# Row lists of a sparse expert layer: one-hot rows pick by pick with scalar comparisons, in place of 16 picks at once

## The chip, the cores and the metric

The kernel runs on one core of a Trainium2 chip. The core has TensorE (PE) for matrix products, VectorE (DVE), ScalarE (ACT) and GpSimd (POOL) for elementwise work, and SyncE (SP), which only issues DMAs. SBUF is the working memory with 128 partitions; PSUM receives PE's results. The metric is the device time of one execution in microseconds.

## The reference, cut to what matters

The program is one decoder layer on x of shape (16, 256, 128) in f32: a delta-rule attention with short and long convolutions, a cross attention, and a layer of eight experts of which each token takes its best two. The change touches the last part only:

```python
x = x + ffn(layernorm(x))            # 4096 tokens of 128

logits = xf @ gate_w                 # 4096 x 8
top_w, top_idx = jax.lax.top_k(logits, 2)
top_w = softmax(top_w)
combine = zeros((t, e)).at[arange(t)[:, None], top_idx].add(top_w)
h = gelu(einsum('td,edf->tef', xf, w1) + b1)
y = einsum('tef,efd->ted', h, w2) + b2
out = einsum('ted,te->td', y, combine)
```

## The kernel before

The program runs stage after stage: load and normalise, project, delta rule, convolutions, gate, a second norm, cross attention, and then `sparse_experts`, which is the last stage. Engines run their own instruction streams and meet only at semaphores; every stream here is written out by hand.

`sparse_experts` computes only the two chosen experts of each token. There are 4096 tokens and two picks of each, 8192 picks, held as `PICKS` = 64 columns on 128 partitions. Routing gives each pick a slot, so that the picks of one expert lie together and each expert's slots are padded to whole blocks of 128. There are `BLOCKS` = 71 blocks. A slot is cut into `part[:, 0]`, its block, and `part[:, 1]`, its lane within the block (lines 2438 to 2441).

The lists that say which token row stands in which slot are then made by matmuls (lines 2443 to 2454 on DVE, 2284 to 2291 on POOL, 2339 to 2343 on ACT, 2554 to 2562 on PE). For each of the 64 columns, PE multiplies a one-hot row of the lane (`in_lane`, 128 wide) with a one-hot row of the block (`in_block`, 71 wide) that carries a tag: once the token's partition number plus one (`tagged[..., 0, :]`, made by ACT with the scale `row_no`), once the number of the column (`tagged[..., 1, :]`, made by POOL with `pick_no`). The sum over all columns stands in the PSUM tile `listed`. The work goes in four chunks of `CHUNK` = 16 columns, with two buffers for each of `in_block`, `in_lane` and `tagged`. From the third chunk on an engine waits for `list_ready`, which PE raises when it has read the chunk of that buffer. PE waits for `row_tagged`, `pick_tagged` and `lanes_ready`.

In the DVE stream, `at_or_after` and `expert_int` (lines 2455 to 2460: the expert of each block) stand behind the last chunk, and `row_pad`, `row_sum`, `to_row` and `from_row` (lines 2464 to 2473) behind the wait for the finished lists. With `from_row` POOL begins to gather token rows by indirect DMA, and a loop over the 71 blocks follows: POOL gathers rows (line 2296), PE transposes them and multiplies with both weight matrices of the block's expert, ACT applies gelu, DVE splits and copies, POOL scatters the result to memory (line 2309). At the end the results of both picks of each token come back by DMA, are weighed and added to x, and x is stored.

Of the kernel before, what the change touches and what calls it, by code (L numbers as in the profile page):

```python
# [5 lines left out]
F32 = mybir.dt.float32  # L6
F16 = mybir.dt.float16
I32 = mybir.dt.int32
ALU = mybir.AluOpType
ACT = mybir.ActivationFunctionType  # L10
AX = mybir.AxisListType

P = 128
# [12 lines left out]
BLOCKS = (2 * B * L + E * (P - 1)) // P  # L26
# [2101 lines left out]
def sparse_experts(nc, g, w):  # L2128
# [6 lines left out]
    PICKS = 2 * TILES  # L2135
    XBUF, YBUF, HBUF, LEAD, TABLE = 8, 4, 3, 3, 8
    CHUNK = 16
    with ExitStack() as ctx:
        sb = lambda n, s, d: ctx.enter_context(nc.sbuf_tensor(n, s, d))
        sem = lambda n: g.semaphore(nc, n)  # L2140
# [31 lines left out]
        earlier = sb("fearlier", [P, E, E], F32)  # L2172
        lane = sb("flane", [P, P], F16)
        block_no = sb("fblock_no", [P, BLOCKS], F16)
        pick_no = sb("fpick_no", [P, PICKS], F16)
        row_no = sb("frow_no", [P, 1], F32)
        spare = sb("fspare", [P, BLOCKS], F32)
        blocks_int = sb("fblocks_int", [P, E], I32)
# [6 lines left out]
        slot = sb("fslot", [P, PICKS], F32)  # L2185
        slot_int = sb("fslot_int", [P, PICKS], I32)
        part_int = sb("fpart_int", [P, 2, PICKS], I32)
        part = sb("fpart", [P, 2, PICKS], F16)
        in_lane = sb("fin_lane", [P, 2, CHUNK, P], F16)
        in_block = sb("fin_block", [P, 2, CHUNK, BLOCKS], F32)  # L2190
        tagged = sb("ftagged", [P, 2, CHUNK, 2, BLOCKS], F16)
        at_or_after = sb("fat_or_after", [P, BLOCKS, E], F32)
        expert_sum = sb("fexpert_sum", [P, BLOCKS], F32)
# [21 lines left out]
        rows_high, rows_low, rows_stored = sem("ff_rows_high"), sem("ff_rows_low"), sem("ff_rows_stored")  # L2215
        turned, xt_ready, logits_ready = sem("ff_turned"), sem("ff_xt_ready"), sem("ff_logits_ready")
        gap_ready, exp_ready, chosen_ready, places_ready = sem("ff_gap_ready"), sem("ff_exp_ready"), sem("ff_chosen_ready"), sem("ff_places_ready")
        blocks_ready, lanes_ready, row_tagged, pick_tagged = sem("ff_blocks_ready"), sem("ff_lanes_ready"), sem("ff_row_tagged"), sem("ff_pick_tagged")
        list_ready, from_ready, to_ready, experts_ready = sem("ff_list_ready"), sem("ff_from_ready"), sem("ff_to_ready"), sem("ff_experts_ready")
        gathered = [sem(f"ff_gathered{n}") for n in range(XBUF)]  # L2220
        scattered = [sem(f"ff_scattered{n}") for n in range(YBUF)]
# [33 lines left out]
        @block.gpsimd  # L2255
        def _(pool):
            step = Chain(pool, pool_steps)
            for e in range(E):
                step(nc.gpsimd.memset(rank[:, e:e + 1], float(E - e)))
            step(nc.gpsimd.memset(chosen[:, TILES], 0.0))  # L2260
            step(nc.gpsimd.memset(below[:], 1.0))
            step(nc.gpsimd.memset(ones[:], 1.0))
            step(nc.gpsimd.memset(earlier[:], 1.0))
            step(nc.gpsimd.memset(b1h[:], 0.0))
            step(nc.gpsimd.memset(b2h[:], 0.0))
            step.settle()
            step(nc.gpsimd.affine_select(out=below[:], in_=below[:], compare_op=ALU.is_gt, fill=0.0, base=0,
                                         pattern=[[1, P]], channel_multiplier=-1))
            step(nc.gpsimd.affine_select(out=earlier[:], in_=earlier[:], compare_op=ALU.is_gt, fill=0.0, base=0,
                                         pattern=[[1, E], [-1, E]], channel_multiplier=0))  # L2270
            step(nc.gpsimd.iota(lane[:], [[1, P]], base=0, channel_multiplier=0, allow_small_or_imprecise_dtypes=True))
            step(nc.gpsimd.iota(block_no[:], [[1, BLOCKS]], base=0, channel_multiplier=0, allow_small_or_imprecise_dtypes=True))
            step(nc.gpsimd.iota(pick_no[:], [[1, PICKS]], base=0, channel_multiplier=0, allow_small_or_imprecise_dtypes=True))
            step(nc.gpsimd.iota(row_no[:], [[1, 1]], base=1, channel_multiplier=1, allow_small_or_imprecise_dtypes=True))
            step(nc.gpsimd.iota(spare[:], [[P, BLOCKS]], base=2 * TOKENS + 1, channel_multiplier=1, allow_small_or_imprecise_dtypes=True))
            step(nc.gpsimd.tensor_tensor(one_hot[:], g.ident[:, 0:E].unsqueeze(2).to_broadcast([P, E, P]),
                                         g.ident[:, C:C + E].unsqueeze(2).to_broadcast([P, E, P]), ALU.add))
            step.settle()
            pool.sem_inc(constants, 1)
            for i in range(GROUPS):  # L2280
                pool.wait_ge(rows_high, i + 1)
                nc.gpsimd.tensor_tensor(rows[:, group(i), 1], xn[:, group(i)], rows[:, group(i), 0],
                                        ALU.subtract).then_inc(rows_low, 1)
            for n in range(PICKS // CHUNK):
                at = slice(n * CHUNK, (n + 1) * CHUNK)
                pool.wait_ge(blocks_ready, n + 1)
                if n >= 2:
                    pool.wait_ge(list_ready, n - 1)
                nc.gpsimd.tensor_tensor(tagged[:, n % 2, :, 1], in_block[:, n % 2],
                                        pick_no[:, at].unsqueeze(2).to_broadcast([P, CHUNK, BLOCKS]),  # L2290
                                        ALU.mult).then_inc(pick_tagged, 1)

            def gather(b):
                if b >= XBUF:
                    pool.wait_ge(flipped, b - XBUF + 1)
                nc.gpsimd.indirect_dma_start(xg[:, b % XBUF], None, rows_store.ap(),  # L2296
                                             bass.IndirectOffsetOnAxis(from_row[:, b:b + 1], axis=0)
                                             ).then_inc(gathered[b % XBUF], 16)

            pool.wait_ge(rows_stored, 16 * GROUPS)  # L2300
            pool.wait_ge(from_ready, 1)
            for b in range(XBUF - 2):
                gather(b)
            pool.wait_ge(to_ready, 1)
            for b in range(BLOCKS):
                if b + XBUF - 2 < BLOCKS:
                    gather(b + XBUF - 2)
                pool.wait_ge(y_copied, b + 1)
                nc.gpsimd.indirect_dma_start(y_store.ap(), bass.IndirectOffsetOnAxis(to_row[:, b:b + 1], axis=0),  # L2309
                                             ys[:, b % YBUF], None).then_inc(scattered[b % YBUF], 16)  # L2310

        @block.scalar
        def _(act):
# [22 lines left out]
                nc.scalar.activation(rows[:, group(i), 0], xn[:, group(i)], ACT.Copy).then_inc(rows_high, 1)  # L2336
            act.wait_ge(gap_ready, 1)
            nc.scalar.activation(max2[:], max2[:], ACT.Exp).then_inc(exp_ready, 1)
            for n in range(PICKS // CHUNK):
                act.wait_ge(blocks_ready, n + 1)  # L2340
                if n >= 2:
                    act.wait_ge(list_ready, n - 1)
                nc.scalar.activation(tagged[:, n % 2, :, 0], in_block[:, n % 2], ACT.Copy, scale=row_no[:]).then_inc(row_tagged, 1)
            for b in range(BLOCKS):
                act.wait_ge(hidden_ready, b + 1)
                if b >= 2:
                    act.wait_ge(h_low, b - 1)
                nc.scalar.activation(h32[:, b % 2].rearrange("p c n -> p (c n)"), ph[b % HBUF][:], ACT.Gelu,  # L2348
                                     scale=1 / WS).then_inc(gelu_ready, 1)
# [5 lines left out]
            for n in range(4):  # L2355
                act.wait_ge(fetched[n], 32)
                for t in range(TILES // 4):
                    tile = n * (TILES // 4) + t
                    last = nc.scalar.activation(yt[:, n, 0, t], yt[:, n, 0, t], ACT.Copy, scale=share[:, 0, tile:tile + 1])
# [3 lines left out]
        def _(dve):  # L2363
            step = Chain(dve, dve_steps)
# [14 lines left out]
            for i in range(0, GROUPS, 2):  # L2379
                for t in range(i * GROUP, i * GROUP + GROUP):  # L2380
                    last = nc.vector.tensor_scalar(xn[:, t], g.x[:, t], mean_var[:, t, 0:1], rstd[:, t:t + 1],
                                                   ALU.subtract, ALU.mult)
# [57 lines left out]
            step.settle()  # L2440
            step(nc.vector.tensor_copy(part[:], part_int[:]))
            step.settle()
            for n in range(PICKS // CHUNK):
                at = slice(n * CHUNK, (n + 1) * CHUNK)
                if n >= 2:
                    dve.wait_ge(row_tagged, n - 1)
                    dve.wait_ge(pick_tagged, n - 1)
                    dve.wait_ge(list_ready, n - 1)
                nc.vector.tensor_tensor(in_block[:, n % 2], part[:, 0, at].unsqueeze(2).to_broadcast([P, CHUNK, BLOCKS]),  # L2449
                                        block_no[:].unsqueeze(1).to_broadcast([P, CHUNK, BLOCKS]),  # L2450
                                        ALU.is_equal).then_inc(blocks_ready, 1)
                nc.vector.tensor_tensor(in_lane[:, n % 2], part[:, 1, at].unsqueeze(2).to_broadcast([P, CHUNK, P]),
                                        lane[:].unsqueeze(1).to_broadcast([P, CHUNK, P]),
                                        ALU.is_equal).then_inc(lanes_ready, 1)
            step(nc.vector.tensor_tensor(at_or_after[:], block_no[:].unsqueeze(2).to_broadcast([P, BLOCKS, E]),
                                         first_block[:].unsqueeze(1).to_broadcast([P, BLOCKS, E]), ALU.is_ge))
            step.settle()
# [52 lines left out]
            for n in range(4):  # L2510
                dve.wait_ge(fetched[n], 32)
                for t in range(TILES // 4):
                    tile = n * (TILES // 4) + t
                    last = nc.vector.scalar_tensor_tensor(out=g.x[:, tile], in0=yt[:, n, 1, t], scalar=share[:, 1, tile:tile + 1],
                                                          in1=g.x[:, tile], op0=ALU.mult, op1=ALU.add)
# [157 lines left out]
```

## Time and profile before

| | |
|---|---|
| time, median of three runs | 1250.81 us (1246.38 to 1252.05) |
| the profiled execution | 1243.24 us, of which span 1241.5 us |
| PE busy | 846.7 us (68%) |
| DVE busy | 835.0 us (67%) |
| ACT busy | 616.8 us (50%) |
| POOL busy | 386.9 us (31%) |
| mean granted TensorE clock | 0.817 |
| the making of the row lists | 999.57 to about 1023.2 us of the span |

Busy shares are means over stages with different limits, so they don't say what a stage waits for. The chain of waits follows the last instruction back to what released it. A timeline row gives the start of an instruction, its duration, its engine and line, what it writes and reads, and in brackets how long its engine was idle before and what ended that. A duration is from start to end; instructions that follow each other on an engine overlap a little, so in a run of equal ones their distance is shorter than their duration.

### The profile page before, as it was taken

The page shows a single profiled execution, that of the slowest core. Times are in us where ns is not written, and L with a number is a line of the kernel's source. Part 1 is how long each engine was busy: PE and PEld are TensorE (multiplying, and loading weights), DVE is VectorE, ACT ScalarE, POOL GpSimd, SP SyncE. Part 2 cuts the span into 40 slices and gives each one's busy share as a digit, 9 for nine tenths or more (in the row PEclk, how much of TensorE's full clock was granted, in tenths as well). Part 3 has the DMA queues.
Part 4 walks back from the last instruction along what each step waited for, and adds up shares of the span by engine and source line. Part 5 has one row for each costly group of instructions (what it writes and reads, how often), then busy time and mean ns, then how long its engine had stood idle before and what let it go on. Part 6 is the DMA issues. An engine that isn't in the chain of part 4 may idle for free. (4 is left out here: it accounts for less than half of the span.)

```text
span 1241.5 us, 29349 instructions
## 1 busy us (share of the span) xinstructions
PE 846.7 (68%) x10618; PEld 613.3 (49%) x10618; DVE 835.0 (67%) x1900; ACT 616.8 (50%) x1143; POOL 386.9 (31%) x429
## 2 busy tenths in 40 slices
PE   3895664455763489956733568999984737988980
PEld 2553443344553246635623445666653626666660
DVE  6446768869988644654899638878886484555555
ACT  4565342166767843347742545566553524444443
POOL 0233547312000012430000213223332356777771
PEclk9996556579895589978867569999997558999996
DMA  7110000022210366630000200000000201111117
GB/s 215 58 68 18 0 1 0 1 99 84 97 60 1 130 205 229 225 97 16 1 1 0 107 29 1 1 2 1 1 1 2 68 0 44 53 51 52 51 53 211
DMA packets 63669, 72.48 MB, mean 58 GB/s; under 512 B 7192, under 2 KB 52272, under 8 KB 63072
## 3 DMA queue, kind: packets, MB, share of 16 engines
q1 hardware_dynamic: 59040, 61.98, 15.1%
q0 software_dynamic: 4544, 9.32, 2.5%
q8 instruction: 60, 0.98, 0.3%
q14 instruction: 25, 0.20, 0.0%
HBM read 43.36 MB, written 13.24 MB: 46 GB/s over the span
## 5 line engine op out<-in xcount | busy, mean ns | idle before, releaser
L1940 POOL TENSOR_TENSOR xes<-xes,xrs 128x1024 f32<-128x1024 f32 x32 | 60.8, 1902 | 166.7 <-DVE xrs L2011 166.7
L2348 ACT ACTIVATE fh<-ff 128x512 f32<-128x512 f32 x71 | 42.4, 597 | 103.0 <-PE ff L80 101.9
L2309 POOL DMA_INDIRECT ff_y<-fys,fto_row x71 | 74.6, 1051 | 25.6 <-issue 17.7
L2296 POOL DMA_INDIRECT fxg<-ff_rows,ffrom_row x71 | 69.0, 972 | 25.7 <-issue 20.1
L2507 DVE COPY fys<-ff 128x128 f32<-128x128 f32 x71 | 20.7, 291 | 71.3 <-PE ff L2598 71.3
L80 PE MATMUL ff<-fxb,expert_w 128*128 128x128 f16 x284 | 65.0, 229 | 0.0
L78 PE MATMUL ff<-fxb,expert_w 128*128 128x128 f16 x284 | 65.0, 229 | 0.0
L2582 PE MATMUL ff<-fone_hot,fb1h 128*128 x284 | 63.4, 223 | 1.0
L79 PE MATMUL ff<-fxb,expert_w 128*128 128x128 f16 x284 | 62.8, 221 | 0.0
L1097 ACT ACTIVATE wide_tt<-s_tt 32x256 f16<-32x256 f16 x128 | 53.0, 414 | 7.6 <-POOL wide_ak L1003 5.7
L1397 ACT ACTIVATE fir_rows_out<-fir_acc 128x323 f32<-128x323 f32 x64 | 28.0, 441 | 57.2 <-PE fir_acc L1418 56.8
L78 PE MATMUL xscore<-xvw,xpt 128*128 128x128 f16 x256 | 46.4, 224 | 14.0 <-DVE xpt L2024 14.0
L1433 PE MATMUL fir<-fir_pick,fir_rows_out 128*128 128x64 f32 x256 | 55.7, 299 | 0.0
L2594 PE MATMUL ff<-expert_w,fh 128*128 x284 | 55.0, 275 | 0.9 <-DVE fh L2493 0.7
L2009 DVE TENSOR_REDUCE xmx<-xes 128x16 f32<-128x1024 f32 x32 | 39.0, 1219 | 23.1 <-ACT xes L1971 23.1
L2024 DVE TENSOR_TENSOR xpt<-xturned,xpt 128x1024 f16<-128x1024 f32 x32 | 39.2, 1224 | 22.2 <-ACT xpt L1965 22.2
L2493 DVE TENSOR_TENSOR fh<-fh 128x512 f16<-128x512 f32 x71 | 48.6, 685 | 3.1 <-ACT fh L2353 3.1
L2596 PE MATMUL ff<-expert_w,fh 128*128 x284 | 50.7, 219 | 0.0
L1433 PEld LDWEIGHTS fir<-fir_pick,fir_rows_out 128*128 128x128 f32 x256 | 38.1, 188 | 23.5 <-issue 15.7
L2016 DVE TENSOR_REDUCE xmx<-xscore 128x16 f32<-128x1024 f32 x32 | 37.2, 1162 | 14.9 <-PE xscore L80 14.9
L1928 POOL TENSOR_SCALAR xminus_ident<-ident 128x128 f16<-128x128 f32 x1 | 0.5, 530 | 148.8 <-POOLq L246 148.8
L1167 DVE COPY wide_ak<-s_ak 32x512 f16<-32x512 f16 x128 | 42.9, 335 | 5.6 <-POOL wide_ak L1003 4.2
(490 smaller groups left out, 3543.4 us busy)
## 6 DMA issues: line engine op xcount, KB each, us to landing
toep<-fir_rows SPq DMA_DIRECT2D x32, 646.0 KB, 3.9
expert_halves<-expert_half SPq DMA_DIRECT2D x8, 512.0 KB, 2.6
s_vb<-vb SPq DMA_DIRECT2D x16, 256.0 KB, 2.3
s_ak<-ak SPq DMA_DIRECT2D x16, 256.0 KB, 2.3
wide_ak<-arena SPq DMA_DIRECT2D x16, 256.0 KB, 2.3
expert_w<-expert_halves SPq DMA_DIRECT2D x4, 1024.0 KB, 8.5
arena<-ff_y SPq DMA_DIRECT2D x8, 512.0 KB, 7.2
x_tok<-in_x SPq DMA_DIRECT2D x4, 512.0 KB, 5.1
```

The source lines that it names most:

```text
L78: bass_tensor.matmul(out, ah, bh, start=start, stop=False, **kw)
L79: bass_tensor.matmul(out, ah, bl, start=False, stop=False, **kw)
L80: return bass_tensor.matmul(out, al, bh, start=False, stop=stop, **kw)
L1097: last = nc.scalar.activation(wide_tt[rows, k, :, :, c, :].rearrange("p a h n -> p (a h) n"), s_tt[rows, q, k].rearrange("p a h n -> p (a ...
L1433: nc.tensor.matmul(out, from_rows[:, 0:P], pick[:].rearrange("p c t -> p (c t)"), start=True, stop=False, skip_group_check=True)
L1940: nc.gpsimd.tensor_tensor(heads(es, i), heads(es, i), rs[:, i % DEEP].unsqueeze(2).to_broadcast([P, XH, SKV]), ALU.mult).then_inc(p_ready, 1)
L2296: nc.gpsimd.indirect_dma_start(xg[:, b % XBUF], None, rows_store.ap(), bass.IndirectOffsetOnAxis(from_row[:, b:b + 1], axis=0)).then_inc(g ...
L2309: nc.gpsimd.indirect_dma_start(y_store.ap(), bass.IndirectOffsetOnAxis(to_row[:, b:b + 1], axis=0), ys[:, b % YBUF], None).then_inc(scatte ...
L2493: nc.vector.tensor_tensor(h16[:, b % HBUF, 1], h32[:, b % 2], h16[:, b % HBUF, 0], ALU.subtract).then_inc(h_low, 1)
L2582: nc.tensor.matmul(out, b1h[:, cols], one_hot[:, at].rearrange("p e n -> p (e n)"), start=True, stop=False)
L2594: nc.tensor.matmul(py[b % 2][:, 0:2 * D], h16[:, b % HBUF, 0, c], w2[:, 2 * c * D:2 * c * D + 2 * D], start=c == 0, stop=False, skip_group ...
L2596: nc.tensor.matmul(out, h16[:, b % HBUF, 1, c], w2[:, 2 * c * D:2 * c * D + D], start=False, stop=False, skip_group_check=True)
```

## The change

The four chunks and both buffers of `in_lane` and `tagged` stay. `in_block` and `pick_no` go. DVE now makes, for each of the 16 columns of a chunk, two instructions: one compares the 71 block numbers with the column's block (a [P, 1] scalar) and multiplies by `row_no` (a second [P, 1] scalar), which writes the row tag directly; the other compares the 128 lane numbers with the column's lane. POOL makes the pick tag the same way, with the number of the column as an immediate. ACT has no part in it any more. `part` becomes f32. POOL no longer waits for `in_block`, only for `part` (`parts_ready`). What PE does is unchanged.

```diff
-        part = sb("fpart", [P, 2, PICKS], F16)
+        part = sb("fpart", [P, 2, PICKS], F32)
-        in_block = sb("fin_block", [P, 2, CHUNK, BLOCKS], F32)
...
-            step(nc.gpsimd.iota(pick_no[:], [[1, PICKS]], base=0, channel_multiplier=0, allow_small_or_imprecise_dtypes=True))
...
             for n in range(PICKS // CHUNK):
-                at = slice(n * CHUNK, (n + 1) * CHUNK)
-                pool.wait_ge(blocks_ready, n + 1)
+                pool.wait_ge(parts_ready, 1)
                 if n >= 2:
                     pool.wait_ge(list_ready, n - 1)
-                nc.gpsimd.tensor_tensor(tagged[:, n % 2, :, 1], in_block[:, n % 2],
-                                        pick_no[:, at].unsqueeze(2).to_broadcast([P, CHUNK, BLOCKS]),
-                                        ALU.mult).then_inc(pick_tagged, 1)
+                for k in range(CHUNK):
+                    last = nc.gpsimd.tensor_scalar(tagged[:, n % 2, k, 1], block_no[:], part[:, 0, n * CHUNK + k:n * CHUNK + k + 1],
+                                                   float(n * CHUNK + k), ALU.is_equal, ALU.mult)
+                last.then_inc(pick_tagged, 1)
...
-            for n in range(PICKS // CHUNK):
-                act.wait_ge(blocks_ready, n + 1)
-                if n >= 2:
-                    act.wait_ge(list_ready, n - 1)
-                nc.scalar.activation(tagged[:, n % 2, :, 0], in_block[:, n % 2], ACT.Copy, scale=row_no[:]).then_inc(row_tagged, 1)
...
+            dve.sem_inc(parts_ready, 1)
             for n in range(PICKS // CHUNK):
-                at = slice(n * CHUNK, (n + 1) * CHUNK)
                 if n >= 2:
-                    dve.wait_ge(row_tagged, n - 1)
-                    dve.wait_ge(pick_tagged, n - 1)
                     dve.wait_ge(list_ready, n - 1)
-                nc.vector.tensor_tensor(in_block[:, n % 2], part[:, 0, at].unsqueeze(2).to_broadcast([P, CHUNK, BLOCKS]),
-                                        block_no[:].unsqueeze(1).to_broadcast([P, CHUNK, BLOCKS]),
-                                        ALU.is_equal).then_inc(blocks_ready, 1)
-                nc.vector.tensor_tensor(in_lane[:, n % 2], part[:, 1, at].unsqueeze(2).to_broadcast([P, CHUNK, P]),
-                                        lane[:].unsqueeze(1).to_broadcast([P, CHUNK, P]),
-                                        ALU.is_equal).then_inc(lanes_ready, 1)
+                for k in range(CHUNK):
+                    pick = slice(n * CHUNK + k, n * CHUNK + k + 1)
+                    row = nc.vector.tensor_scalar(tagged[:, n % 2, k, 0], block_no[:], part[:, 0, pick], row_no[:],
+                                                  ALU.is_equal, ALU.mult)
+                    in_row = nc.vector.tensor_scalar(in_lane[:, n % 2, k], lane[:], part[:, 1, pick], None, ALU.is_equal)
+                row.then_inc(row_tagged, 1)
+                in_row.then_inc(lanes_ready, 1)
```

## Rows read from the trace of the kernel before

**Rows 1.** Chain of waits, the row lists: start us, us, what.

```profile
999.57 1.34 DVE fin_block L2449
...
1017.01 4.07 POOL ftagged L2289
...
1021.17 2.06 PE ff L2559 x16
```

**Rows 2.** Timeline of the row lists: start us, us, engine, instruction, idle before.

```profile
999.57 1.34 DVE L2449 TENSOR_TENSOR fin_block<-fpart,fblock_no 128x1136 f32<-128x1136 f16 x1
1000.83 2.28 DVE L2452 TENSOR_TENSOR fin_lane<-fpart,flane 128x2048 f16<-128x2048 f16 x1
1000.95 1.26 ACT L2343 ACTIVATE ftagged<-fin_block,frow_no 128x1136 f16<-128x1136 f32 x1 [9.23 <-DVE fin_block L2449]
1001.00 4.06 POOL L2289 TENSOR_TENSOR ftagged<-fin_block,fpick_no 128x1136 f16<-128x1136 f32 x1 [15.96 <-DVE fin_block L2449]
1003.03 3.22 DVE L2449 TENSOR_TENSOR fin_block<-fpart,fblock_no 128x1136 f32<-128x1136 f16 x1
...
1008.38 3.21 DVE L2449 TENSOR_TENSOR fin_block<-fpart,fblock_no 128x1136 f32<-128x1136 f16 x1
...
1019.06 2.62 DVE L2455 TENSOR_TENSOR fat_or_after<-fblock_no,ffirst_block 128x568 f32<-128x568 f16 x1
```

**Rows 3.** Windows: PE, PEld, DVE, ACT, POOL busy (x), PEclk, DMA, GB/s.

```profile
999.00:1024.00 25.00, 8.21 (x64) 7.17 (x64) 24.22 (x18) 6.34 (x5) 16.25 (x4) 0.51 0.00 0
...
1080.00:1130.00 50.00, 44.62 (x515) 33.55 (x513) 26.75 (x76) 23.21 (x38) 38.42 (x39) 1.00 0.18 52
```

**Rows 4.** Groups of DVE by form: busy us, mean ns of one, idle before.

```profile
L2509 DVE TENSOR_TENSOR fys<-fys,ff 128x128 f32<-128x128 f32 x71 | 20.4, 287 | 2.4
L1244 DVE COPY wide_tt<-vb 32x256 f16 x60 | 12.8, 213 | 3.2 <-issue 2.4
L2514 DVE SCALAR_TENSOR_TENSOR x_tok<-arena,fshare,x_tok 128x128 f32<-128x128 f32 x32 | 8.7, 345 | 9.1 <-DMA arena<-ff_y 9.1
...
L1235 DVE COPY vb<-s_vb 128x1024 f16<-128x1024 f16 x1 | 0.4, 426 | 0.0
```

**Rows 5.** Timeline of DVE, two runs of instructions with [P,1] scalars.

```profile
7.04 2.42 DVE L429 TENSOR_SCALAR w_tap<-w_nat,cw 128x128 f32<-128x128 f32 x12
...
963.91 4.20 DVE L2381 TENSOR_SCALAR fxn<-x_tok,fmean_var,frstd 128x128 f32<-128x128 f32 x16 [0.16 <-DVE fshift L2375]
```

**Rows 6.** Small instructions of POOL: durations ns min/median/max; then timeline.

```profile
L1521 POOL TENSOR_SCALAR m_pad<-m x8: 252/252/1274, 552.2 to 555.5; 128x16 f32<-128x16 f32 x8
...
704.59 0.53 POOL L1928 TENSOR_SCALAR xminus_ident<-ident 128x128 f16<-128x128 f32 x1 [148.81 <-POOLq L246]
...
110.38 0.75 POOL L747 TENSOR_TENSOR kv<-qkn,negb 128x128 f32<-128x128 f32 x2
...
111.66 0.39 POOL L747 TENSOR_TENSOR kv<-qkn,negb 128x128 f32<-128x128 f32 x1
```

**Rows 7.** Timeline, three places where DVE and POOL work side by side.

```profile
301.57 7.89 DVE L1167 COPY wide_ak<-s_ak 32x512 f16<-32x512 f16 x4
...
302.09 6.92 POOL L1006 MEMSET ak<- 128x8192 f16 x1 [45.64 <-DMA s_ak<-ak]
...
139.67 0.62 POOL L742 TENSOR_TENSOR kv<-v,bv 128x256 f32 x1
139.92 0.91 DVE L653 TENSOR_TENSOR qkn<-arena,qk_norm 128x512 f32 x1 [0.26 <-DVE kqt L673]
140.24 1.20 POOL L747 TENSOR_TENSOR kv<-qkn,negb 128x128 f32<-128x128 f32 x2
...
552.06 0.66 DVE L1603 TENSOR_SCALAR stf<-sums 128x512 f32<-128x512 f32 x1
552.16 3.62 POOL L1521 TENSOR_SCALAR m_pad<-m 128x16 f32<-128x16 f32 x8 [0.17 <-POOL m_pad L1514]
...
552.64 0.67 DVE L1604 TENSOR_SCALAR stf<-sums 128x512 f32<-128x512 f32 x1
```

More of the change, by code:

```diff
@@ L2174, in sparse_experts @@
         block_no = sb("fblock_no", [P, BLOCKS], F16)
-        pick_no = sb("fpick_no", [P, PICKS], F16)
         row_no = sb("frow_no", [P, 1], F32)
@@ L2217, in sparse_experts @@
         gap_ready, exp_ready, chosen_ready, places_ready = sem("ff_gap_ready"), sem("ff_exp_ready"), sem("ff_chosen_ready"), sem("ff_places_ready")
-        blocks_ready, lanes_ready, row_tagged, pick_tagged = sem("ff_blocks_ready"), sem("ff_lanes_ready"), sem("ff_row_tagged"), sem("ff_pick_tagged")
+        parts_ready = sem("ff_parts_ready")
+        lanes_ready, row_tagged, pick_tagged = sem("ff_lanes_ready"), sem("ff_row_tagged"), sem("ff_pick_tagged")
         list_ready, from_ready, to_ready, experts_ready = sem("ff_list_ready"), sem("ff_from_ready"), sem("ff_to_ready"), sem("ff_experts_ready")
```

## Prediction

> **What bounds the kernel now.** I read the chain of waits across the end of routing first. Between 999.57 and 1023.2 us every piece of it is the making of the row lists: in_block and in_lane on DVE four times over, then the last tagging on POOL (4.07 us), then PE's last 16 matmuls (2.06 us) [rows 1]. Nothing else of the kernel can run there, because the gathers need the finished lists. The stage therefore lies wholly on the path that sets the end, and a microsecond more in it is a microsecond more in the total.
>
> The chain names DVE, but the timeline of the same stretch says what really limits it [rows 2]. The first in_block takes 1.34 us, the second 3.22 us, with the same shape. The second begins at 1003.03, POOL's tagging ends at 1005.06, and in_block ends at 1006.25, that is 1.19 us after POOL. POOL's tagging began at 1001.00 while in_lane ran until 1003.11, and it ended 1.95 us after that. So the operations exclude each other: in_lane, then tagging, then in_block. Their spacing adds up: 2.2 + 1.95 + 1.19 = 5.34 us, which is the distance of 1003.03 to 1008.38. at_or_after, with 568 columns, shows it once more: 2.62 us, ending 0.6 us after POOL. ACT's tagging (1.26 us) runs beside all of it and is never last. A chunk of 16 picks costs 5.34 us, 0.334 us per pick.
>
> Behind the stage comes the loop over 71 blocks, in which POOL is busy 38.4 of 50 us with issuing, at a granted clock of 1.00. In the stage itself the clock is 0.51, near the 1.2 GHz level, already now [rows 3]. A longer stage has no high clock to lose, and the loop is unchanged, so I shift it as a block.
>
> **The change part by part.** It removes 4 in_block operations and 4 wide in_lane operations from DVE, 4 ACT taggings (hidden: 0 us), 4 wide POOL taggings, and one iota far ahead, where POOL waits for other engines anyway (0 us). The wait of POOL for the first in_block goes. It is worth 1.4 us to POOL's start, and the pieces below run from 999.57 for both engines, so it is in the sum. It adds 64 narrow in_lane operations (128 columns, f16, one [P,1] scalar) and 64 row tags (71 columns, f16, two such scalars) on DVE, and 64 pick tags (71 columns, one such scalar and an immediate) on POOL.
>
> DVE's price. A run of 12 one-scalar operations of 128 f32 columns takes 2.42 us, of which one lasts 0.278: spacing (2.42 - 0.278)/11 = 0.195 us. A run of 16 two-scalar ones takes 4.20 us: (4.20 - 0.343)/15 = 0.257 us [rows 5]. The second scalar costs 0.062 us. At what rate did the columns run? An operation of 128x128 f32 with two tensors and no scalar lasts 0.287 us, with one [P,1] scalar 0.345 us; the one-tensor, one-scalar operation lasts only 0.278, 0.067 less, which is half of 128 columns at the 1.03 ns that wide in_lane and in_block show, (2.28 - 1.34)/(2048 - 1136) [rows 2, 4, 5]. So it streams two columns in the time of one, and 0.195 is 0.067 of stream and 0.128 fixed; with two scalars 0.190 fixed. An f16 copy goes from 213 to 426 ns for 768 more columns, 0.277 ns each [rows 4]. At that rate in_lane is 0.128 + 0.035 = 0.163, the row tag 0.190 + 0.020 = 0.210, together 0.373 us per pick, 64 x 0.373 = 23.9 us. If comparisons get one column per 1.03 ns, it is 0.260 + 0.263 = 0.523 and 33.5 us. If the scalars cost nothing, 0.186 less per pick, it is 0.19 and 12 us. I take 23.9, since all conditions but the comparison itself are those of the rows. DVE alone is thus no faster than the 21.6 us that the four chunks take now.
>
> POOL's price. No row has this form. A scalar operation of 16 columns lasts 0.252 us, one of 128 columns 0.530, two-tensor ones of 128 columns are 0.365 apart [rows 6]. Between the first two, 71 columns give 0.252 + 0.278 x 55/112 = 0.389 us; a [P,1] scalar read for it I put at DVE's 0.06: 0.45 us, 64 x 0.45 = 28.8 us. Bounds: 0.25 (16 us) and 0.60 (0.53 and a scalar; 38 us).
>
> How the two combine. DVE's narrow operations read one tensor, so the exclusion of today's two-tensor operations need not hold for them. But the trace has one-tensor DVE operations beside POOL: four f16 copies that begin at 301.57 take 7.89 us and end 0.45 us after a POOL memset of 6.92 us; and POOL's first narrow scalar operation lasts 1.27 us in place of 0.25 and ends 0.1 us after two DVE scalar operations that began around it [rows 6, 7]. So they exclude each other too. The handover gives something back: in_block ended 1.19 after POOL where 1.34 is its own length, 0.15 overlapped [rows 2]. Short operations take turns: DVE's L653 begins at 139.92 while POOL's L742 runs to 140.29, and ends at 140.83; POOL's next pair begins at 140.24 and takes 1.20 in place of 0.75 us [rows 6, 7]. With 64 pick tags there are up to 64 such handovers to DVE: 23.9 + 28.8 - 64 x 0.15 = 43.1 us. Behind the last tag come 0.09 us of signalling and PE's 2.06 us, as now [rows 1]. New end of the stage: 999.57 + 43.1 + 2.15 = 1044.8, now 1023.2: **+21.6 us**.
>
> What is queued behind waits: PE's matmuls of a chunk wait for all three marks and POOL's is the last; DVE waits for list_ready from chunk 2 on, but its work is then only postponed into a time in which POOL would otherwise hold it up. at_or_after (some 0.75 us alone) and its two followers sit behind DVE's last in_lane and in front of what follows the lists; 0.75 + 0.74 + 0.20 fits under PE's 2.06 us and is costed at nothing. Without that cover it would be up to 1.7 us.
>
> The skill bears on this twice. The Trainium skill, SBUF — State Buffer, Who interferes with whom, says that a DVE instruction with at most one SBUF input outside the two-port modes does not contend with GpSimd, and that otherwise one fully blocks for the whole instruction. The trace agrees with the blocking for wide operations [rows 2]. By its first half the change would end the blocking if the modes were not entered, which is the first rival below, and by its second half nothing would overlap, the second. The Trainium skill, VectorE: DVE Perf Modes, The perf-mode tier table, lets 16-bit scalar operations run four columns a cycle and two-tensor ones two at most; that speaks for the change, but its section on the trn2 errata says that many small tiles pay the fixed latency per tile, and the rows here put the fixed part at 0.128 of 0.163 us.
>
> **The rivals.**
> *No exclusion.* If the narrow operations leave POOL alone, POOL sets the pace: 28.8 + 2.15 = 31.0 us against 23.7, +7.3 us; with POOL at 0.389 it is +3.4 us, with DVE as the bound 23.9 + 2.15, +2.4 us. For it: each DVE operation now reads one tensor, and no row shows a comparison of this form. Against: the two cases of [rows 7].
> *No overlap, or a dear POOL tag.* Fully in turn it is 52.7 + 2.15 = 54.9, +31.2 us; with POOL at 0.60 and the 9.6 us of overlap 23.9 + 38.4 - 9.6 + 2.15 = 54.9, the same; with both +40.8 us. For it: DVE's two back-to-back operations at 552.06 kept POOL out until both were done [rows 7], and two operations and a scalar in one POOL instruction have no row here.
> *Not slower.* Place: the four periods of 5.34 us. If a [P,1] scalar costs nothing on f16 data and POOL's tag costs its floor of 0.25 us, without exclusion, POOL's 16.1 + 2.15 = 18.3 us against 23.7 gives -5.4 us. It decides once a pick costs under 0.334 us on the slower engine. Against: both scalar rows on DVE, and 128 POOL columns at 0.53.
> That the change does not do what it says is excluded; the operations are in the code one for one.
>
> **How the numbers follow.** The profiled execution took 1243.24 us (span 1241.5), the median of three runs is 1250.81. Its own time becomes 1243.2 + 21.6 = 1264.8; on the median 1250.8 + 21.6 = 1272.4 us, which I give. Main case 0.56 (1263 to 1280), no exclusion 0.20 (1253 to 1259), no overlap or dear tag 0.19 (1280 to 1292), not slower 0.05 (1240 to 1250). The range 1253 to 1290 leaves out the last and the top of the third. Half a per cent (6.25 us) is about what a measurement of this kernel tells from no change. Of the 0.20 of no exclusion 0.12 falls within it, of the 0.05 of not slower 0.02, and 0.03 lies below 1244.5: faster 0.03, within 0.14, slower 0.83.
>
> **What would show it.** Main case: fin_lane x64 spaced alone about 0.16 us, but DVE and POOL alternating, with durations above 0.25 us (in_lane) and 0.45 us (tags); the last PE chunk ends about 1045 on the old axis; the first gather at 1047. No exclusion: constant DVE durations of 0.24 and 0.29 us while POOL is busy, and DVE idle for list_ready. Starved POOL: no tag ends before DVE has finished chunk 1. The forecast falls if POOL's tag is under 0.3 us or over 0.6 us, if an in_lane is no shorter than 0.34 us without POOL beside it, or if the loop behind changes its length.

## The result and the profile after

The changed kernel takes 1268.71 us (median of four runs, 1267.78 to 1270.89) against 1250.46 us before: ratio 1.0163, 95% interval 1.0137 to 1.0189, so 17 to 24 us slower. The forecast was 1272.4 us, range 1253 to 1290.

The two profiled spans differ by 26.1 us (1267.6 and 1241.5), and cut at the row lists they show where. The lists begin at 1005.29 in place of 999.57, through code that the change doesn't touch (the runs below begin it anywhere from 999.0 to 1005.2): 5.7 us of scatter, since runs with and without the change lie at both ends of it. The lists themselves take 1046.27 - 1005.29 = 41.0 us in place of 1023.23 - 999.57 = 23.7: +17.3 us. Behind them come 221.3 us in place of 218.3 (219.6 to 221.2 in the runs below, those of the kernel before with a small edit included, so this is no effect of the change either). So the row lists explain 17.3 us, about what the medians differ by, 18.3.

The timeline of the row lists after: POOL, then PE, then places of DVE. They answer to [rows 2].

```profile
1005.30 38.82 POOL L2287 TENSOR_SCALAR ftagged<-fblock_no,fpart 128x71 f16<-128x71 f16 x64 [14.67 <-DVEq L2436]
...
1015.17 2.05 PE L2551 MATMUL ff<-ftagged,fin_lane 128*128 128x142 f16 x16 [14.15 <-POOL ftagged L2287]
...
1044.22 2.05 PE L2551 MATMUL ff<-ftagged,fin_lane 128*128 128x142 f16 x16 [6.88 <-issue]
...
1008.26 0.34 DVE L2444 TENSOR_SCALAR fin_lane<-flane,fpart 128x128 f16<-128x128 f16 x1
1008.52 0.30 DVE L2442 TENSOR_SCALAR ftagged<-fblock_no,fpart,frow_no 128x71 f16<-128x71 f16 x1
1008.73 0.24 DVE L2444 TENSOR_SCALAR fin_lane<-flane,fpart 128x128 f16<-128x128 f16 x1
...
1016.48 0.29 DVE L2442 TENSOR_SCALAR ftagged<-fblock_no,fpart,frow_no 128x71 f16<-128x71 f16 x1
1016.68 0.24 DVE L2444 TENSOR_SCALAR fin_lane<-flane,fpart 128x128 f16<-128x128 f16 x1
1016.85 0.29 DVE L2442 TENSOR_SCALAR ftagged<-fblock_no,fpart,frow_no 128x71 f16<-128x71 f16 x1
...
1028.64 0.30 DVE L2442 TENSOR_SCALAR ftagged<-fblock_no,fpart,frow_no 128x71 f16<-128x71 f16 x1 [4.62 <-PE ff L2551]
...
1034.93 0.73 DVE L2447 TENSOR_TENSOR fat_or_after<-fblock_no,ffirst_block 128x568 f32<-128x568 f16 x1
...
1046.31 0.23 DVE L2456 SCALAR_TENSOR_TENSOR frow_pad<-ff,fspare 128x71 f32<-128x71 f32 x1 [9.63 <-PE ff L2551]
```

and the durations of one, over the whole stage (ns, min/median/max):

```profile
L2287 POOL TENSOR_SCALAR ftagged<-fblock_no,fpart x64: 538/546/805, 1005.3 to 1043.6; 128x71 f16<-128x71 f16 x64
L2444 DVE TENSOR_SCALAR fin_lane<-flane,fpart x64: 235/283/343, 1005.6 to 1034.8; 128x128 f16<-128x128 f16 x64
```

POOL works from the first microsecond to 1044.12 without a pause: 38.82 us for 64 tags, 0.607 each. DVE is done with its comparisons at 1035.0, makes at_or_after and its two followers, and then waits 9.63 us for the lists. The bound has moved from two engines that take turns to POOL alone. at_or_after takes 0.73 us where it took 2.62 [rows 2], which brings nothing, since DVE waits behind it.

Pieces of the chain of waits in the same stretch (start us, us, what) give the distance of the tags:

```profile
1008.24 0.55 POOL ftagged L2287
1008.86 0.55 POOL ftagged L2287
...
1018.85 0.67 POOL ftagged L2287
1019.60 0.67 POOL ftagged L2287
...
1025.29 0.55 POOL ftagged L2287
1025.90 0.56 POOL ftagged L2287
```

A tag follows the other after 0.62 us at first, after 0.74 from 1014.4 to 1024, and after 0.62 once DVE has stopped to wait for list_ready. In the first stretch DVE gives way (an in_lane of 0.34 in place of 0.24, its picks 0.41 apart), in the second POOL does, and a tag comes exactly once in two picks of 0.371 us. So the narrow instructions do disturb each other, but by 0.1 us at a time. The longest tag, 0.805 us, is the one that begins at 1035.28 and meets DVE's wide at_or_after (1034.93 to 1035.66).

### The profile page after: what moved, and what is told of

Its sections match the earlier page's. It is cut to its first block and busy times, and to the rows that moved or that the text cites. A ratio compares the mean times of both kernels' runs of the same rounds, so it can differ in the third digit from the quotient of the medians.

```text
span 1267.6 us, 29521 instructions
## 1 busy us (share of the span) xinstructions
PE 853.5 (67%) x10618; PEld 617.1 (49%) x10618; DVE 838.9 (66%) x2020; ACT 611.8 (48%) x1139; POOL 408.5 (32%) x488
## 5 line engine op out<-in xcount | busy, mean ns | idle before, releaser
L2307 POOL DMA_INDIRECT ff_y<-fys,fto_row x71 | 75.9, 1069 | 26.9 <-issue 18.3
L78 PE MATMUL xscore<-xvw,xpt 128*128 128x128 f16 x256 | 47.1, 226 | 14.0 <-DVE xpt L2024 14.0
L80 PE MATMUL xscore<-xvw,xpt 128*128 128x128 f16 x256 | 46.9, 225 | 0.0
```

Of the source, the lines that this page charges most:

```text
L78: bass_tensor.matmul(out, ah, bh, start=start, stop=False, **kw)
L80: return bass_tensor.matmul(out, al, bh, start=False, stop=stop, **kw)
```

## Experiments

All lengths are those of the row lists, from the first instruction behind part to the end of PE's last chunk (kernel before 23.7 us, changed kernel 41.0 us). They don't contain the scatter of the stages ahead. Each is read from one execution; e1, whose row lists are those of the changed kernel, gives 41.6 us, so two executions of the same lists lie 0.6 us apart.

**e3: strictly in turn.** Does DVE's work overlap with POOL's in the changed kernel at all?

```diff
                 pool.wait_ge(parts_ready, 1)
+                if n >= 1:
+                    pool.wait_ge(lanes_ready, n)
...
             for n in range(PICKS // CHUNK):
+                dve.wait_ge(pick_tagged, n + 1)
                 if n >= 2:
                     dve.wait_ge(list_ready, n - 1)
```

> The changed kernel with DVE's and POOL's work of a chunk strictly in turn: DVE's chunk n waits for POOL's tags of chunk n, and POOL's chunk n+1 for DVE's chunk n. Nothing of the one runs beside the other. Theory A (POOL's own tag costs 0.50 us, DVE's pick 0.373 us, and they mostly overlap in the changed kernel): 4 x (16 x 0.50 + 16 x 0.373) = 56 us, a stage of 58 us in place of 41.0, +17 us on the changed kernel. Theory B (they excluded each other there already, so POOL's own share was 38.8 - 23.9 = 14.9 us): 4 x (3.7 + 6.0) = 39 us, a stage of 41 us, no change.

Timeline of POOL in this kernel, and two pieces of its chain of waits:

```profile
1004.95 9.52 POOL L2289 TENSOR_SCALAR ftagged<-fblock_no,fpart 128x71 f16<-128x71 f16 x16 [14.68 <-DVEq L2438]
1020.71 9.79 POOL L2289 TENSOR_SCALAR ftagged<-fblock_no,fpart 128x71 f16<-128x71 f16 x16 [6.24 <-DVE fin_lane L2447]
1036.73 8.55 POOL L2289 TENSOR_SCALAR ftagged<-fblock_no,fpart 128x71 f16<-128x71 f16 x16 [6.22 <-issue]
1051.50 8.55 POOL L2289 TENSOR_SCALAR ftagged<-fblock_no,fpart 128x71 f16<-128x71 f16 x16 [6.22 <-issue]
...
1065.21 0.16 DVE fin_lane L2447
1065.37 0.21 DVE ftagged L2445
...
1066.26 2.07 PE ff L2554 x16
```

The row lists take 1068.33 - 1004.95 = 63.4 us, and the whole 1291.12 us in one run. Theory A holds, theory B (41 us) falls. With nothing beside it POOL needs 9.52 + 9.79 + 8.55 + 8.55 = 36.4 us for its 64 tags. In the changed kernel it needs 38.8, so all of DVE's work beside it costs 2.4 us (3.1 in e1, where POOL's run is 39.46 us). A DVE pick is 0.16 + 0.21 = 0.37 us, as predicted. Of the 5.4 us by which A's 58 us were short, 4.4 are the tag, put at 0.50 us and 0.57 on average; the rest is mostly the handover, 6.2 us from the end of POOL's chunk to its next in place of 6.0.

**e4: DVE's comparisons once more.** One more in_lane for each pick, into a scratch tile.

```diff
+                    nc.vector.tensor_scalar(extra[:, n % 2 * CHUNK + k], lane[:], part[:, 1, pick], None, ALU.is_equal)
                     row = nc.vector.tensor_scalar(tagged[:, n % 2, k, 0], block_no[:], part[:, 0, pick], row_no[:],
```

> The changed kernel with a second in_lane comparison for each pick, written to a scratch tile: 64 more DVE instructions of 0.163 us, 10.4 us of DVE work. Theory A (POOL's tags set the pace, DVE's work is cover): DVE's pick goes from 0.373 to 0.536 us, under POOL's 0.607; the stage grows only by what a DVE instruction beside costs a tag, some (38.8 - 32)/128 = 0.05 us each, +3.4 us. Theory B (exclusive turns): +10.4 us.

```profile
1000.18 37.31 POOL L2288 TENSOR_SCALAR ftagged<-fblock_no,fpart 128x71 f16<-128x71 f16 x64 [14.69 <-DVEq L2437]
...
1037.60 2.05 PE L2553 MATMUL ff<-ftagged,fin_lane 128*128 128x142 f16 x16 [6.80 <-POOL ftagged L2288]
```

The timeline shows that 64 more DVE instructions don't lengthen POOL's run at all: 37.31 us, 1.5 less than in the changed kernel. The row lists take 39.5 us. B's +10.4 is refuted, and so is A's small surcharge per DVE instruction: what DVE costs POOL depends on how the two rhythms meet (0.74 us in one stretch above, 0.62 in the other), more than on how much DVE does. In e1, with the changed kernel's own instructions, the stretch of 0.74 us fell into the first chunk and not the second, and in e4 there is none.

**e2: POOL without a part.** The pick tag as DVE's third narrow instruction.

```diff
-                for k in range(CHUNK):
-                    last = nc.gpsimd.tensor_scalar(tagged[:, n % 2, k, 1], block_no[:], part[:, 0, n * CHUNK + k:n * CHUNK + k + 1],
...
+                    tag = nc.vector.tensor_scalar(tagged[:, n % 2, k, 1], block_no[:], part[:, 0, pick], float(n * CHUNK + k),
+                                                  ALU.is_equal, ALU.mult)
```

> The changed kernel with the pick tag on DVE too, as a third narrow instruction for each pick; POOL does nothing in the row lists. Measures DVE's prices without POOL beside it. By the prices of the prediction a pick is 0.373 + 0.128 + 0.020 = 0.521 us, 64 x 0.521 = 33.3, and with PE's last chunk a stage of 35.5 us against 41.0: -5.5 us on the changed kernel, by both theories. If the last comparison's price is right, the three instructions are spaced 0.210, 0.148 and 0.163 us.

PE's chunks start 8.31 us apart (timeline below), 0.519 us per pick against 0.521 expected; the row lists take 35.5 us, as expected, 5.5 less than in the changed kernel. The three instructions follow each other after 0.208, 0.148 and 0.162 us, where 0.210, 0.148 and 0.163 were expected, so DVE's prices stand one by one.

```profile
1022.05 2.05 PE L2546 MATMUL ff<-ftagged,fin_lane 128*128 128x142 f16 x16 [6.26 <-DVE fin_lane L2438]
1030.36 2.05 PE L2546 MATMUL ff<-ftagged,fin_lane 128*128 128x142 f16 x16 [6.26 <-DVE fin_lane L2438]
```

Even with no POOL at all, three narrow instructions are 11.8 us slower than the wide form before.

**e1 and e9: what a POOL instruction costs.** e1 puts runs of six into idle time early in the stage:

```diff
+            for k in range(6):
+                nc.gpsimd.tensor_scalar(t_tag[:, k], block_no[:], row_no[:], float(k + 1), ALU.is_equal, ALU.mult)
...
```

> Measures the price of POOL's tag by itself: five runs of six scalar instructions into scratch tiles, early in the stage, where POOL is otherwise idle: the tag's own form (71 columns, f16, a [P,1] scalar and an immediate), two immediates, one comparison alone, f32 in and out, and 16 columns. Theory A (the pace of the row lists is POOL's own price): the tag's form lasts 0.50 us or more with no DVE operation of the row lists beside it. Theory B (the sum of exclusive turns): alone it is near the 0.389 to 0.45 us of the prediction or less, and the 0.55 us in the changed kernel is waiting for DVE. If the [P,1] scalar is what is dear, two immediates are at least 0.06 us cheaper; if the second operation is, the comparison alone is. 16 columns against 71 give the price of a column, forecast 2.5 ns. The time of the whole moves by under 3 us.

e9 is e3 with ten runs of eight ahead of chunk 0, DVE waiting for their end:

```diff
+            for k in range(8):
+                nc.gpsimd.tensor_scalar(u["low"][:, k], block_no[:], row_no[:], float(k + 1), ALU.is_equal, ALU.mult)
+            for k in range(8):
+                nc.gpsimd.tensor_scalar(u["high"][:, k], block_no[:], row_no[:], float(k + 41), ALU.is_equal, ALU.mult)
...
+            for k in range(8):
+                nc.gpsimd.tensor_scalar(u["mult"][:, k], block_no[:], 2.0, None, ALU.mult)
```

> The kernel of e3 (DVE and POOL strictly in turn), with ten runs of eight POOL instructions into scratch tiles ahead of chunk 0, while DVE waits: nothing works beside POOL. Asks two things. First, which feature made the tag dearer than the 0.389 us that was interpolated from a plain multiplication: if it is the kind of operation, one plain multiplication by a constant at 71 columns (f16, and from f32) lasts about 0.39 us and a comparison with two constants about 0.47; if it is f16 input, the multiplication from f32 is the cheaper of the two. The [P,1] scalar should cost 0.07 us and 55 columns 0.20 us, as in e1. Second, why tags in chunks 0 and 1 were 0.617 us apart and most in chunks 2 and 3 0.514: the tag's form is run with the constants 1 to 8 and 41 to 48, and with scalars from columns 0 to 7 and 40 to 47 of part. If the distance hangs on the constant or on the scalar's address, the runs differ by 0.1 us; if it hangs on the place in the instruction stream, they don't differ in this way. The whole is longer than e3 by 80 x about 0.5 = 40 us.

Timeline of POOL in e9, nothing beside it (mult and cast are plain multiplications, imm has two constants, one is a lone comparison):

```profile
1005.20 4.71 POOL L2287 TENSOR_SCALAR fu_low<-fblock_no,frow_no 128x71 f16<-128x71 f16 x8 [14.68 <-DVEq L2463]
1009.98 4.35 POOL L2289 TENSOR_SCALAR fu_high<-fblock_no,frow_no 128x71 f16<-128x71 f16 x8
1014.30 4.66 POOL L2291 TENSOR_SCALAR fu_plow<-fblock_no,fpart 128x71 f16<-128x71 f16 x8
1019.03 4.35 POOL L2293 TENSOR_SCALAR fu_phigh<-fblock_no,fpart 128x71 f16<-128x71 f16 x8
```

and the durations of one (ns, min/median/max):

```profile
L2289 POOL TENSOR_SCALAR fu_high<-fblock_no,frow_no x8: 542/544/547, 1010.0 to 1013.8; 128x71 f16<-128x71 f16 x8
...
L2295 POOL TENSOR_SCALAR fu_imm<-fblock_no x8: 468/470/472, 1023.3 to 1026.9; 128x71 f16<-128x71 f16 x8
L2297 POOL TENSOR_SCALAR fu_one<-fblock_no,frow_no x8: 462/464/472, 1027.4 to 1030.5; 128x71 f16<-128x71 f16 x8
L2299 POOL TENSOR_SCALAR fu_mult<-fblock_no x8: 398/400/413, 1030.9 to 1033.4; 128x71 f16<-128x71 f16 x8
L2301 POOL TENSOR_SCALAR fu_cast<-fspare x8: 398/400/404, 1033.8 to 1036.3; 128x71 f16<-128x71 f32 x8
...
L2305 POOL TENSOR_SCALAR fu_short<-fblock_no,frow_no x8: 346/347/357, 1041.4 to 1044.1; 128x16 f16<-128x16 f16 x8
```

A plain multiplication of 71 columns lasts 0.400 us, from f16 and from f32 alike. The [P,1] scalar adds 0.074 (544 - 470), the second operation 0.080 (544 - 464); 0.400 + 0.074 + 0.080 is the tag's 0.54 within 0.01. A column of the tag costs (544 - 347)/55 = 3.6 ns, and 0.29 us of the tag don't depend on the columns. The forecast had 2.5 ns, read from two multiplications with one operation each [rows 6]. The 1.1 ns between them, over 71 columns, is 0.078 us, so the second operation seems to be paid per column; that is an estimate, as no run took the lone operation at two widths. f32 in and out makes no difference (0.543, e9). In e1 the tag's form (beside DVE's statistics) and 16 columns (beside nothing) gave the same 0.544 and 0.347 us. So theory A holds here too: the 0.55 us of the changed kernel is POOL's own price, and not waiting for DVE. In the middle runs of e1 DVE's normalising stood beside them (a comparison alone took up to 0.641 us), which is why e9 repeats them.

The distance of the tags follows the constant that they multiply by. Runs with the constants 1 to 8 took 4.71 and 4.66 us, those with 41 to 48 took 4.35 both times, whichever scalar they read, and the chunks behind them again took 9.50, 9.79, 8.55 and 8.55 us. Single tags show it to the instruction. These are the constants 42 to 45:

```profile
1010.49 0.54 POOL L2289 TENSOR_SCALAR fu_high<-fblock_no,frow_no 128x71 f16<-128x71 f16 x1
1011.01 0.55 POOL L2289 TENSOR_SCALAR fu_high<-fblock_no,frow_no 128x71 f16<-128x71 f16 x1
1011.62 0.54 POOL L2289 TENSOR_SCALAR fu_high<-fblock_no,frow_no 128x71 f16<-128x71 f16 x1
1012.14 0.55 POOL L2289 TENSOR_SCALAR fu_high<-fblock_no,frow_no 128x71 f16<-128x71 f16 x1
```

The tag with 44 comes 0.62 us after the one before it, those with 43 and 45 after 0.51. In e3 and e9, with nothing beside POOL and the first tag of each chunk left aside, every tag with a constant from 4 to 31 comes after 0.62 us. Above 32 only those with a multiple of 4 do, and the others come after 0.51. The place in the stream does not fit. The tag with 44 is the fourth of its run here and the thirteenth of its chunk in e3, and the step at the constant 4 stands at the fourth tag in the runs with 1 to 8 and at the fifth in chunk 0. Nor does the buffer fit, as chunks 0 and 2 write the same one. Why the constant matters stays open, and no run gave the same picks other constants. It makes some 33 tags 0.1 us dearer, 3.4 of the 36.4 us.

**e5 and e6: one half of the change alone.** In e5 (shown) the tags are narrow and in_lane is wide again, from an f16 copy of part; in e6 the same replacement is made the other way in the kernel before, so in_lane is narrow (from an f32 copy) and the rest wide.

```diff
-                    in_row = nc.vector.tensor_scalar(in_lane[:, n % 2, k], lane[:], part[:, 1, pick], None, ALU.is_equal)
+                nc.vector.tensor_tensor(in_lane[:, n % 2], part16[:, 1, at].unsqueeze(2).to_broadcast([P, CHUNK, P]),
+                                        lane[:].unsqueeze(1).to_broadcast([P, CHUNK, P]), ALU.is_equal)
```

> The changed kernel with one half undone: in_lane is one wide comparison of two tensors again (2.28 us for 16 picks), row and pick tags stay narrow. Theory A (POOL's pace): DVE's chunk is 16 x 0.21 + 2.2 = 5.6 us, under POOL's 8.0 to 9.7, so the stage stays at 41 us if a wide DVE instruction delays POOL no more than narrow ones, and grows by up to 4 x 2.2 = 8.8 us if each in_lane shuts POOL out for its whole length, in the way in which it did before the change. Theory B (sum of turns): less DVE work by 4 x 0.4 us, stage 39 to 40 us.

> The kernel before with the other half alone: in_lane narrow, 16 comparisons of 0.163 us (2.6 us a chunk), in_block and both tagging passes wide as before. If narrow DVE instructions and a wide POOL instruction exclude each other, the period is 1.19 + 1.95 + 2.6 = 5.8 us in place of 5.34, stage 25.5 us against 23.7, +1.8 us on the kernel before. If they run side by side, as theory A has it for the narrow POOL tags, the period is in_block + in_lane = 1.26 + 2.6 = 3.9 us and the stage 18 us, -5.5 us. This part alone would then be a gain.

Durations (ns, min/median/max) of POOL's tag and DVE's in_lane in e5, then in e6, and POOL's timeline in e6:

```profile
L2288 POOL TENSOR_SCALAR ftagged<-fblock_no,fpart x64: 537/543/3311, 1000.2 to 1045.4; 128x71 f16<-128x71 f16 x64
L2448 DVE TENSOR_TENSOR fin_lane<-fpart,flane x4: 2277/2278/2278, 1003.7 to 1031.8; 128x2048 f16<-128x2048 f16 x4
```

```profile
L2290 POOL TENSOR_TENSOR ftagged<-fin_block,fpick_no x4: 2082/2102/2105, 1002.3 to 1019.6; 128x1136 f16<-128x1136 f32 x4
L2455 DVE TENSOR_SCALAR fin_lane<-flane,fpart x64: 240/242/2148, 1002.1 to 1023.7; 128x128 f16<-128x128 f16 x64
...
1008.05 2.10 POOL L2290 TENSOR_TENSOR ftagged<-fin_block,fpick_no 128x1136 f16<-128x1136 f32 x1 [3.65 <-DVE fin_block L2451]
1013.80 2.10 POOL L2290 TENSOR_TENSOR ftagged<-fin_block,fpick_no 128x1136 f16<-128x1136 f32 x1 [3.65 <-DVE fin_block L2451]
```

Exclusion is real, and beside a wide instruction it is paid in full, whichever engine has to wait. In e6 a narrow in_lane of 0.242 us that meets POOL's wide tagging lasts 2.15 us; the period is 13.80 - 8.05 = 5.75 us (5.8 expected with exclusion) and the row lists take 25.3 us, +1.6. In e5 a POOL tag that meets the wide in_lane lasts up to 3.31 us, and the row lists take 47.9 us, 6.9 more than in the changed kernel, of the 8.8 expected at most. Theory B, with its 39 to 40 us, falls here too. So narrow in_lane helps only beside narrow tags, and neither half is a gain alone.

**e7 and e8: POOL taken out of the wide form.** If in the kernel before the shared turns are the cost, taking POOL's pass away must be a gain. e7 lets DVE multiply (in_block now f16, the pick numbers written out over 71 columns); e8 lets ACT do it in 16 narrow activations per chunk. The lines of e7 come first, then those of e8; POOL's pass is deleted in both.

```diff
+                dve.wait_ge(blocks_ready, n + 1)
+                nc.vector.tensor_tensor(tagged[:, n % 2, :, 1], in_block[:, n % 2], pick_no[:, at],
+                                        ALU.mult).then_inc(pick_tagged, 1)
```

```diff
+                for k in range(CHUNK):
+                    last = nc.scalar.activation(tagged[:, n % 2, k, 1], in_block[:, n % 2, k], ACT.Copy,
+                                                scale=float(n * CHUNK + k))
+                last.then_inc(pick_tagged, 1)
```

> The kernel before with the pick tag taken off POOL: DVE multiplies in_block, now f16, with a written-out f16 table of the pick numbers, so that POOL has no part in the row lists and nothing excludes DVE. Per chunk 1.26 (in_block) + 2.2 (in_lane) + 1.2 (tag, at one column per 1.03 ns) or 0.65 (at two) = 4.1 to 4.7 us in place of 5.34: stage 4 x 4.1 to 4.7 + 2.1 = 18.5 to 21 us against 23.7, -2.7 to -5 us on the kernel before. If DVE was limited by its own work and not by POOL, it is slower by 4 x 1.2 us at most.

> The kernel before with the pick tag on ACT, as 16 narrow activations per chunk with an immediate scale, behind ACT's wide row tag; POOL has no part in the row lists. ACT per chunk 1.26 + 16 x about 0.16 = 3.8 us, DVE 1.26 + 2.2 = 3.47 us, both in place of a period of 5.34. Stage 1.34 + 4 x 3.8 + 2.1 = 18.7 us against 23.7: -5 us on the kernel before, about 1245. If a narrow activation is spaced 0.25 us, the period is 5.3 us and nothing is gained.

Durations in e7 of DVE's three, then the timeline of e8, ACT and DVE:

```profile
L2441 DVE TENSOR_TENSOR fin_block<-fpart,fblock_no x4: 1331/1332/1342, 1004.6 to 1016.9; 128x1136 f16<-128x1136 f16 x4
L2444 DVE TENSOR_TENSOR fin_lane<-fpart,flane x4: 2281/2284/2284, 1005.8 to 1018.2; 128x2048 f16<-128x2048 f16 x4
L2448 DVE TENSOR_TENSOR ftagged<-fin_block,fpick_no x4: 737/741/743, 1008.0 to 1020.4; 128x1136 f16<-128x1136 f16 x4
```

```profile
1003.93 1.25 ACT L2334 ACTIVATE ftagged<-fin_block,frow_no 128x1136 f16<-128x1136 f32 x1
1005.08 2.52 ACT L2336 ACTIVATE ftagged<-fin_block 128x71 f16<-128x71 f32 x16
...
1000.23 2.28 DVE L2447 TENSOR_TENSOR fin_lane<-fpart,flane 128x2048 f16<-128x2048 f16 x1
1003.68 2.28 DVE L2447 TENSOR_TENSOR fin_lane<-fpart,flane 128x2048 f16<-128x2048 f16 x1
```

Without POOL in_block lasts 1.33 us every time, where the second to fourth took 3.2 [rows 2]. The period falls from 5.34 to 4.11 us in e7 (one more DVE pass costs 0.74 us, less than the waiting that it ends) and to 3.6 to 3.8 us in e8, and the row lists to 18.7 and 18.1 us from 23.7. On the whole e8 gives 1242.66 us against 1246.97, ratio 0.997 (0.9948 to 0.9992); e7 1245.06, ratio 0.9991 (0.9966 to 1.0016), not told from no change, with 5.0 us less in the lists. So e8 is 0.3% faster than the kernel before, and the changed kernel 1.6% slower.

## Why the forecast was right, and where it was not

**The stage and the bound: right.** The row lists lie wholly on the path, and the stages on both sides are unchanged: +17.3 us in them, about 18 in the medians. That the kernel before pays for exclusive turns and not for its work is shown by e7 and e8.

**DVE's price: right.** 0.373 us a pick forecast, 0.37 us measured alone (e3), 0.519 for 0.521 with three instructions (e2). The steps held too, each within 0.002 us in e2: 0.128 us fixed, 0.062 per [P,1] scalar, four f16 columns in the time of one. The Trainium skill, VectorE: DVE Perf Modes, The perf-mode tier table, which grants four a cycle to 16-bit scalar operations, agrees with the 0.16 us of in_lane in e3.

**POOL's price: too low.** The term was 0.45 us a tag, 28.8 us in all; alone it is 36.4 us, 0.57 each (e3). The interpolation to 0.389 was good (a plain multiplication measures 0.400), the scalar too (0.074 for 0.06). Missing were the second operation, 0.080 us, and that the tag's full duration of 0.54 us is also about its distance, 0.51 to 0.62 us. The average of 0.57 lay under the upper bound of 0.60, and the range had room for it.

**How the two combine: wrong.** This is the step that failed. The main case added both engines' work and gave back 0.15 us for each handover: 43.1 us. POOL's run was 38.8 us, 2.4 over its time alone, and DVE's 23.9 us vanished beside it (e3), even when they were made half as much again (e4). What happened is the rival without exclusion, with a tag at the dear end: 36.4 + 2.4 + 2.15 = 41.0 us, +17.3. With POOL's true price the main case's own rule would have given 23.9 + 36.4 - 9.6 + 2.15 = 52.9 us, +29.2. So 1272.4 came close because two errors, 7.6 us too little and some 12 too much, nearly cancelled; that the number fits is luck. The signs named for the main case, in_lane above 0.25 us and tags above 0.45, were both met (median 0.283 and 0.546) though its sum was wrong; the one that tells is the rival's, DVE idle for list_ready, 4.62 us before 1028.64. The sign of the change did not depend on either: each engine's own work was over the 21.6 us of the four chunks.

The rows that misled all had an instruction of 0.6 us or more on at least one side, and such a one keeps the other engine out for its length. A DVE instruction of 0.24 us that meets a tag ends 0.1 us late. The Trainium skill, SBUF — State Buffer, Who interferes with whom, has the loser blocked for the whole instruction. e5 and e6 agree with it for wide instructions on either side. Between narrow ones the measurement decides: in_lane's longest duration in the changed kernel is 0.34 us, less than one tag. For which part of its length a tag keeps DVE out was not measured; that it is a small part only is argued from these durations, not shown by itself. Nor do e5 and e6 separate width from kind: the wide instructions there read two tensors, the narrow ones one. On DVE's side width alone is enough, as one-tensor instructions of 512 columns kept POOL out [rows 7]; a wide one-tensor tag on POOL beside narrow DVE instructions was not run.

**What came last next.** PE behind the last tag, 2.15 us, as forecast. at_or_after was hidden, as forecast, and more deeply: DVE was idle for 9.63 us behind it. It cost POOL one longer tag, some 0.26 us.

## What to carry to other kernels

Before a wide instruction is split into narrow ones, price the narrow form on the engine that will run it, each operand and operation by itself, and compare its pace with the present period per item: here POOL's 0.57 us stood against 0.33. Where two engines' wide instructions end each at the other's end, ask first which pass can go to an engine outside the conflict; here ACT did it for less than the waiting cost. And a sum that agrees with the measured time proves no mechanism: run the two engines strictly in turn once, and the overlap can be read off.

## What was not expected of the hardware

- POOL's tag (a [P,1] scalar and two operations) costs 0.29 us whatever its width and 3.6 ns per column. At 71 columns 0.07 us of it are the [P,1] scalar and 0.08 the second operation.
- ACT's narrow activations with a constant scale, 0.247 us long, follow each other every 0.15 us (2.52 us for 16 in e8).
- The distance of POOL's tags follows the constant in them, with nothing beside POOL: 0.62 us for 4 to 31 and for the multiples of 4 above 32, 0.51 us for the others above 32. The cause is open.
- Two engines that disturb each other can fall into step: from 1014.4 to 1024 us POOL made one tag in exactly two DVE picks, and with more DVE work (e4) it was faster.
